# Local attention and gated feed-forward of two layers in one loop of 32 iterations

### Which function is being tuned?

```python
def _layer(x, wqkv, qs, ksc, wo, lg, lb, w1, b1, w2, b2):
    b, n, _ = x.shape
    h = shift_token(x)
    qkv = h @ wqkv
    q, k, v = jnp.split(qkv, 3, axis=-1)
    to_heads = lambda t: t.reshape(b, n, HEADS, DIM_HEAD).transpose(0, 2, 1, 3)
    q, k, v = (to_heads(q), to_heads(k), to_heads(v))
    q = l2norm(q) * qs
    k = l2norm(k) * ksc
    q, k = rotary_xpos(q, k)
    o = local_attention(q, k, v)
    o = o.transpose(0, 2, 1, 3).reshape(b, n, INNER)
    x = x + o @ wo
    h = shift_token(x)
    mu = h.mean(-1, keepdims=True)
    var = h.var(-1, keepdims=True)
    h = (h - mu) / jnp.sqrt(var + 1e-05) * lg + lb
    h = h @ w1 + b1
    a, g = jnp.split(h, 2, axis=-1)
    h = a * jax.nn.gelu(g, approximate=False)
    x = x + h @ w2 + b2
    return x
for l in range(DEPTH):
    x = _layer(x, wqkv[l], q_scale[l], k_scale[l], wo[l], ln_g[l], ln_b[l], w1[l], b1[l], w2[l], b2[l])
```

### What was edited?

The four stages become one, whose loop runs over 32 groups, 16 of each layer, with no break between the layers. In iteration n, each engine works in a fixed order on parts of up to five groups: the rows of group n are shifted, queries and keys made for group n-1, attention done for group n-2, feed-forward for n-3 and its projection for n-4. The orders are written out below for each engine. PSUM banks are shared by all parts, and `after_last` names the last reader that a bank waits for. The shift of the rows by one, which was a matmul with a shift matrix and a copy in the attention, is a DMA in both parts. The eleven root operations stand in one place, `refine_root`, on VectorE. Row normalisation of the feed-forward goes from ScalarE to GpSimd. The weights of both layers are loaded at the start of the stage, and the loop is unrolled.

```diff
-        NEWTON = 11
-        def window_attention(lyr):
+        def local_layers():
+
+            TOTAL = DEPTH * GROUPS
+            QK_RING, SQ_RING, TB_RING, VA_RING = 6, 2, 2, 3
...
+                QK = [PS[:, b:b + 2, :].rearrange("p b c -> p (b c)") for b in (0, 0, 4, 2)]
+                QKT = [PS[:, b:b + 2, :].rearrange("p b c -> p (b c)") for b in (0, 2, 4, 6)]
+                SC = [PS[:, b, :].rearrange("p (n k) -> p n k", k=SEQ) for b in (0, 3, 2, 3)]
+                PTP = [PS[:, b, :] for b in (4, 6, 7, 2)]
+                V = [PS[:, b, :] for b in (6, 6, 5, 2)]
+                AV = [[PS[:, b + s, 0:4 * SEQ].rearrange("p (c q) -> p c q", c=4) for s in range(2)] for b in (4, 4, 6, 2)]
+                YP = [PS[:, b, 0:D] for b in (3, 4, 6, 7)]
+                GP = [PS[:, b, :] for b in (4, 3, 2)]
+                AP = [PS[:, b, :] for b in (5, 7, 6)]
+                HT, HT2, OP = (PS[:, b, :] for b in (0, 4, 7))
...
+                        def normalise_heads(t, m):
+                            k = T * m + t
+                            after(pool, "rx", m)
+                            after(pool, "sm", m, t)
+                            q = qk[k % QK_RING][:, :].rearrange("p (n d) -> p n d", d=HEAD_DIM)
+                            r = root[m % 2][:, 2 * HEADS * t:2 * HEADS * (t + 1)].unsqueeze(2).to_broadcast(
+                                [P, 2 * HEADS, HEAD_DIM])
+                            nc.gpsimd.tensor_tensor(q, q, r, ALU.mult).then_inc(at["kn"], 1)
...
+                        def step(n):
+                            if live(n - 2):
+                                add_rotated(1, n - 2)
+                            if live(n - 3):
+                                deviations(n - 3)
+                                normalise_rows(n - 3)
+                            if live(n - 2):
+                                add_rotated(2, n - 2)
+                                add_rotated(3, n - 2)
+                                normalise_heads(0, n - 2)
+                                normalise_heads(1, n - 2)
+                                normalise_heads(2, n - 2)
+                                normalise_heads(3, n - 2)
...
+                        def refine_root(m):
+                            s, y = ss[m % 2][:, :, :].rearrange("p t n -> p (t n)"), root[m % 2][:, :]
+                            after(dve, "n2", m, T - 1)
+                            after(dve, "kn", m - 2, T - 1)
+                            nc.vector.scalar_tensor_tensor(s, s, 1e-24, s, ALU.max, ALU.max).then_inc(at["rt"], 1)
+                            after(dve, "rt", m, 0)
+                            nc.vector.tensor_scalar(y.bitcast(I32), s.bitcast(I32), -0.5, RSQRT_SEED, ALU.mult, ALU.add
+                                                    ).then_inc(at["rt"], 1)
+                            for k in range(3):
+                                after(dve, "rt", m, 3 * k + 1)
+                                nc.vector.scalar_tensor_tensor(tmp[:, :], y, -0.5, y, ALU.mult, ALU.mult).then_inc(at["rt"], 1)
+                                after(dve, "rt", m, 3 * k + 2)
+                                nc.vector.tensor_tensor(tmp[:, :], tmp[:, :], s, ALU.mult).then_inc(at["rt"], 1)
+                                after(dve, "rt", m, 3 * k + 3)
+                                nc.vector.scalar_tensor_tensor(y, tmp[:, :], 1.5, y, ALU.add, ALU.mult
+                                                               ).then_inc(at["rx"] if k == 2 else at["rt"], 1)
...
+                        def step(n):
+                            if live(n - 2):
+                                rotate_own(2, n - 2)
+                                sum_squares(2, n - 2)
+                            if live(n - 3):
+                                statistics(n - 3)
+                                moments(n - 3)
+                            if live(n - 2):
+                                rotate_other(2, n - 2)
+                                rotate_own(3, n - 2)
+                                sum_squares(3, n - 2)
+                            if live(n - 4):
+                                add_ffn(n - 4)
+                            if live(n - 2):
+                                rotate_other(3, n - 2)
+                                refine_root(n - 2)
+                            if live(n - 1):
+                                rotate_own(0, n - 1)
+                                rotate_other(0, n - 1)
+                                sum_squares(0, n - 1)
+                            if live(n - 3):
+                                gated(0, n - 3)
+                                gated(1, n - 3)
+                                gated(2, n - 3)
+                            if live(n - 2):
+                                maxima(0, n - 2)
+                                subtract(0, n - 2)
+                                maxima(1, n - 2)
+                                denominators(0, n - 2)
+                                reciprocals(0, n - 2)
...
+                        def gates(m):
+                            after(act, "G", m)
+                            after(act, "u", m - 1, NHC - 1)
+                            for k, (_, n) in enumerate(HID_CHUNKS):
+                                op = nc.scalar.activation(gl[k][0:n, :], GP[k][0:n, :], ACT.Gelu,
+                                                          bias=column(f"F3_{layer(m)}_b1", NHC + k)[0:n])
+                            op.then_inc(at["gl"], 1)
...
+                        def step(n):
+                            if live(n - 2):
+                                squares(3, n - 2)
...
+                            if live(n - 3):
+                                gates(n - 3)
+                            if live(n - 2):
+                                copy_heads(0, n - 2)
+                                copy_heads(1, n - 2)
+                                copy_heads(2, n - 2)
+                                exponentials(0, n - 2)
+                                copy_heads(3, n - 2)
+                                exponentials(1, n - 2)
...
+                        def queries_and_keys(t, m):
+                            after(pe, "hTc", m)
+                            weights_here(m, "wqkv", 16)
+                            after_last(pe, m, (
+                                (("hTc", 0, 0),),
+                                (("sb", 0, 1), ("ot", 0, 0)),
+                                (("Y", 1, 1),),
+                                (("oc", 3, 1),),)[t])
+                            after_last(pe, m, (
+                                (("ot", 1, 1),),
+                                (("Tc", 0, 1), ("ot", 0, 0)),
+                                (("oc", 1, 1),),
+                                (("oc", 3, 1),),)[t])
+                            for j in range(2):
+                                op = nc.tensor.matmul(QK[t][:, j * INNER:(j + 1) * INNER], hT1[m % 2][:, t * P:(t + 1) * P],
+                                                      wqkv[layer(m)][:, j * INNER:(j + 1) * INNER], start=True, stop=True)
+                            op.then_inc(at["QK"], 1)
...
+                        def transpose_heads(t, m):
+                            k = T * m + t
+                            after(pe, "kn", m, t)
+                            after_last(pe, m, (
+                                (("ot", 0, -1), ("ot", 1, 0)),
+                                (("gl", 0, 1), ("ot", 3, 0)),
+                                (("gl", 0, 1), ("ot", 2, 0)),
+                                (("u", 2, 1), ("Vc", 1, 0)),)[t])
+                            after_last(pe, m, (
+                                (("ot", 0, -1), ("ot", 1, 0)),
+                                (("gl", 0, 1), ("ot", 3, 0)),
+                                (("u", 0, 1), ("Vc", 2, 0)),
+                                (("u", 1, 1),),)[t])
...
+                        def gate_inputs(m):
+                            after(pe, "hTf", m)
+                            weights_here(m, "ffn", 32)
+                            after_last(pe, m, (("hTf", 0, 0),))
+                            after_last(pe, m, (("ot", 3, -1), ("oc", 3, 0)))
+                            for k, (first, n) in enumerate(HID_CHUNKS):
+                                op = nc.tensor.matmul(GP[k][0:n, :], w1[layer(m)][:, HID + first:HID + first + n], hT2[:, :],
+                                                      start=True, stop=True)
+                            op.then_inc(at["G"], 1)
...
+                        def step(n):
+                            if live(n - 4):
+                                project_ffn(n - 4)
+                            if live(n - 1):
+                                transpose_rows(n - 1)
+                            if live(n - 2):
+                                values(1, n - 2)
+                            if live(n - 1):
+                                queries_and_keys(0, n - 1)
```

(197 more changed lines are left out.)

715 lines of the change are left out of this document (289 added, 426 removed).

### What did one profiled run look like?

How to read it: one execution, slowest core, us unless ns; L and a number is a source line. 1 busy time by engine, 2 the same in 40 slices (tenths; PEclk the granted TensorE clock), 3 DMA queues, 4 the chain that set the end, 5 groups by cost and what they waited for, 6 DMA issues and landing times. The chain is left out here.

```text
span 2657.2 us, 77152 instructions
## 1 busy us (share of the span) xinstructions
PE 2316.4 (87%) x29773; PEld 1628.9 (61%) x29773; DVE 1963.7 (74%) x4950; ACT 1627.9 (61%) x3044; POOL 1339.2 (50%) x1338
## 2 busy tenths in 40 slices
PE   3888899999999699966899999969868999999699
PEld 2666677777777477742566666646525666666465
DVE  4899988889888557765888888734458888887344
ACT  2888888888888467742555555544335555555443
POOL 4677643333433157764666666621046666666321
PEclk9999999999999899987999999989989999999899
DMA  3000110100000000000000000011100000000121
GB/s 118 18 19 18 34 34 27 34 18 19 18 15 14 9 22 18 22 12 10 2 1 0 0 0 0 2 26 31 28 9 1 1 0 0 0 1 2 25 63 48
DMA packets 58932, 47.91 MB, mean 18 GB/s; under 512 B 36000, under 2 KB 45344, under 8 KB 58400
## 3 DMA queue, kind: packets, MB, share of 16 engines
q1 hardware_dynamic: 58656, 44.10, 6.0%
HBM read 31.57 MB, written 4.19 MB: 13 GB/s over the span
## 5 line engine op out<-in xcount | busy, mean ns | idle before, releaser
L1831 POOL TENSOR_TENSOR wa_qk<-wa_qk,wa_tb 128x1024 f32<-128x1024 f32 x128 | 302.2, 2361 | 50.1 <-DVE wa_tb L1902 49.7
L2005 PE MATMUL PS<-wa_wqkv,hT 128*128 128x512 f32 x512 | 263.9, 641 | 70.4 <-ACT hT L1949 35.6
L1826 POOL TENSOR_TENSOR wa_qk<-wa_qk,wa_y 128x1024 f32<-128x1024 f32 x128 | 243.6, 1903 | 158.9 <-DVE wa_y L1854 158.9
L683 DVE TENSOR_REDUCE sa_nmx<-PS 128x16 f32<-128x1024 f32 x192 | 228.4, 1217 | 31.1 <-PE PS L1026 30.5
L1815 POOL TENSOR_TENSOR h<-h,wa_rden 128x512 f32<-128x512 f32 x128 | 133.6, 1044 | 223.9 <-DVE wa_rden L1888 223.9
L1897 DVE TENSOR_TENSOR wa_qk<-PS,wa_own_tab 128x1024 f32<-128x1024 f32 x128 | 156.7, 1224 | 83.4 <-ACT wa_sq L1927 80.0
L1927 ACT ACTIVATE wa_sq<-PS 128x1024 f32<-128x1024 f32 x128 | 131.0, 1023 | 126.4 <-PE PS L2005 126.4
L1063 PE MATMUL PS<-ident,Y 128*128 128x128 f32 x1536 | 200.0, 279 | 3.2 <-ACT Y L896 2.6
L854 ACT ACTIVATE Y<-PS 128x1024 f32<-128x1024 f32 x192 | 187.3, 1019 | 14.2 <-PE PS L1063 13.7
L1941 ACT ACTIVATE wa_oT<-PS 128x256 f32<-128x256 f32 x256 | 84.4, 381 | 173.5 <-PE PS L2033 173.5
L2005 PEld LDWEIGHTS PS<-wa_wqkv,hT 128*128 128x128 f32 x512 | 94.2, 200 | 156.8 <-issue 125.1
(11 more groups left out here) (306 smaller groups left out, 5959.4 us busy)
## 6 DMA issues: line engine op xcount, KB each, us to landing
sa_cg<-ctx_t SPq DMA_DIRECT2D x48, 256.0 KB, 3.0
sa_mraw<-mask_batch_t SPq DMA_DIRECT2D x32, 128.0 KB, 2.8
dl_cg<-ctx_t SPq DMA_DIRECT2D x16, 256.0 KB, 2.7
gf_hs<-Y SPq DMA_DIRECT2D x32, 128.0 KB
y_rows<-gf_xo SPq DMA_DIRECT2D x16, 256.0 KB, 2.3
gf_hs<-Y SPq DMA_DIRECT2D x64, 63.0 KB
wa_wqkv<-weights SPq DMA_DIRECT2D x2, 768.0 KB, 4.2
early<-weights SPq DMA_DIRECT2D x1, 1365.0 KB, 5.9
```

Source lines behind the costliest of these rows:

```text
L683: nc.vector.tensor_reduce(nmx[u][:, :, :].rearrange("p r n -> p (r n)"), SC[u].rearrange("p (n k) -> p n k", k=SEQ), op=ALU.max, axis=AX, ...
L1826: nc.gpsimd.tensor_tensor(q, q, r, ALU.mult).then_inc(wa["qkn"], 1)
L1831: nc.gpsimd.tensor_tensor(q, q, tb[k % 2][:, :], ALU.add).then_inc(wa["sum"], 1)
L2005: op = nc.tensor.matmul(QK[:, j * INNER:(j + 1) * INNER], hT[k // T % 2][:, t * P:(t + 1) * P], wqkv[:, j * INNER:(j + 1) * INNER], start= ...
```

### How long did it take before?

| | |
|---|---|
| time, median of 3 runs | 2659.22 us (2658.6 to 2660.7) |
| time of the profiled execution | 2658.96 us |
| its span | 2657.2 us |
| mean granted TensorE clock | 0.97 |
| busy: PE, DVE, ACT, POOL | 87%, 74%, 61%, 50% |
| instructions | 77152 |

### Faster or slower?

Change in run time: -1.4%.

The kernel with the change takes 2621.63 us in the median of 4 runs (2619.63 to 2624.39), against 2659.18 us in 4 runs of the kernel before: a ratio of 0.9859, 95% interval 0.9842 to 0.9876. It is 1.4% faster, 38 us, where 107 to 114 were forecast. The profiled execution took 2619.88 us, with a span of 2618.1 us.

The account below looks back on a forecast made before the run. TensorE was taken to set the pace, with losses at stage edges. 32 x 41.5 + 50 = 1378 us replaces 1485, a gain of about 107; with the likeliest outcome somewhat better, 2545 us, 2500 to 2605 in 8 of 10 cases.

Parts of the forecast that it names:

- the sum: Merged loop: 32 iterations of 41.5 us plus 50 us make 1378 us in place of 1485, a gain of about 107.
- What bounds the kernel: Old four stages: TensorE sets the pace inside, busy 93.32 of 100 us in attention; about 180 us is filling, draining, edges.
- The 50 us estimated for one fill and one drain: Merged stage: three of four edges go; the one fill and one drain kept cost 50 us.
- Where the old stages begin: Kernel before: four stages run from about 1172 us to the span's end, some 1485 us; TensorE idle 1180 to 1200.
- The iteration of 41.5 us: Merged loop: one iteration comes near 41.5 us, against 40.7 us by matmul counts for attention (32.3) and feed-forward (8.4).
- the cover of the root: Merged iteration: TensorE has some 6 us of feed-forward matmuls to cover the roots and GpSimd's first scaling.
- The 425 ns: Root block: time taken per root operation, so eleven take at most 4.7 us ahead of GpSimd's scaling of four tiles.
- Table loads: ScalarE, each iteration: Gelu and Exp alternate, adding two table loads of 1283 ns, for which ScalarE has slack.
- The danger named: Loop from last query-key matmul back to the next is uncovered: 46.5 us an iteration, about 2710 us; slower given 0.06.
- The last step of the forecast: Whole kernel: likeliest outcome put somewhat better than the gain of about 107 us, at 2545 us.

### Why was the prediction right on the direction and wrong on the size?

The forecast was 2545 us (2500 to 2605); 2621.63 was measured. The main cause is the length of the iteration: 43.09 us instead of the forecast 41.5. On the loop that sets it lay two delays that the sum did not have. Two small root operations on VectorE stood still behind GpSimd's additions: with the root's operations reading at most one operand from SBUF, at the same place in VectorE's order, the kernel took 2545.5 us instead of 2621.6. And VectorE's statistics waited for a DMA: with that wait alone taken away it took 2553.3 us, and with both edits 2464.5.

- **What bounds the kernel: right.** TensorE sets the pace within the old stages, and their edges leave it idle. Of 1465 us, 152 were fills, drains and edges; one loop for all needs 49. The 50 us estimated for one fill and one drain held, and so did the direction.
- **Where the old stages begin: wrong by 20 us.** The prediction counted them from about 1172 us, and took TensorE's silence from 1180 to 1200 us as the first stage's start. The timeline of the kernel before shows VectorE ending the decoder layer at 1191, and the first weight load, a DMA, at 1192:

```profile
1190.13 1.11 DVE L1480 TENSOR_SCALAR Y<-X,dl_mvt,dl_rst 128x128 f32<-128x128 f32 x4 [1.42 <-POOL dl_rst L1386]
1192.46 0.33 SPq L128 DMA_DIRECT2D wa_wqkv<-weights  x1
```

An idle TensorE was taken for the edge of a stage, and 1485 us should have been 1465.
- **The iteration of 41.5 us: mis-sized by 1.6 us, or 51 us in 32.** The step that failed was the cover of the root: the prediction bounded the eleven operations by eleven times 425 ns, 4.7 us, and let some 6 us of TensorE's feed-forward matmuls cover them together with GpSimd's first scaling. The root took 6.5 us, because its first two operations waited for GpSimd's additions: 1.84 and 2.24 us in place of 0.2. The nine others took 2.3 together. Behind the root stand two rotations of 1.2 us that TensorE's transposes also wait for, so that TensorE waited 2.4 us in most iterations. With GpSimd's additions cut to 64 columns, and the root untouched, the two operations took 216 and 282 ns and the kernel 2543.0 us, so they are not slow by themselves; it takes GpSimd's work beside them. About 1.0 of the 1.6 us goes with TensorE's lower clock, for which the sum had no term: the quick iterations took 42.1 us, and most of the others some 43.65.
- **The 425 ns was itself a mean that held this stall.** In the kernel before, the row stands for 96 operations of one form. By the timeline, 67 of them took 0.21 to 0.23 us and 29 took 0.83 to 0.91. Here is one of the long ones beside GpSimd's scaling of the probabilities, and the next of the same form with GpSimd idle:

```profile
1425.44 1.09 POOL L1815 TENSOR_TENSOR h<-h,wa_rden 128x512 f32<-128x512 f32 x1 [3.32 <-DVE wa_rden L1888]
1425.77 0.83 DVE L1854 SCALAR_TENSOR_TENSOR wa_y<-wa_t,wa_y 128x64 f32<-128x64 f32 x1
...
1429.45 0.21 DVE L1854 SCALAR_TENSOR_TENSOR wa_y<-wa_t,wa_y 128x64 f32<-128x64 f32 x1
```

The long one ends at 1426.60, GpSimd's at 1426.53. Read as a cost of the operation, 425 ns was taken along as a bound to a place where GpSimd has longer work.
- **A second wait that was missed.** The statistics of the feed-forward stand early in VectorE's order and wait 1.6 us for the DMA of the rows that the attention has just finished; the rotations of the last tiles and the root stand behind them. Fetching those rows from the layers' entry instead gave 2553.3 us, a gain of 68 against the 76 of the shorter root, and TensorE's wait of 1.0 us in the mean for GpSimd's normalised rows went with it; that kernel computes on other rows, so it measures the wait and is no remedy. Both edits together gave 2464.5, with iterations of 38.2 us and TensorE busy 97%.
- **Table loads: right.** ScalarE has slack for them; without the loads the kernel took 2612.5 us, 9 less.
- **The danger named was near, but another loop came out uncovered.** The loop from the last query-key matmul through squares, roots, four scalings, softmax and output projection was given as the way to a slower kernel, at 46.5 us an iteration. The loop in the trace shares its root, softmax and output projection. But it goes from the last residual addition through the DMA of the feed-forward's rows and VectorE's statistics to the root, and from there through the PSUM bank that the next group's first rotation has to read before TensorE transposes into it. The iteration took 43.09 us in the mean.

Together: 107 us by the sum, less 20 for the wrong start, less 51 for the longer iteration, leaves 36; 38 were measured. The last step of the forecast, from the 2552 us of the sum to 2545, had no term at all. The range was too narrow for a schedule in which every engine has a fixed order.

The traces show the stall as a wait of whole instructions. VectorE's operation ends within 0.1 us of GpSimd's. The Trainium skill says the same in "SBUF — State Buffer", section "Who interferes with whom": a VectorE instruction with two SBUF inputs contends with a GpSimd instruction that reads SBUF, a tensor_scalar in a two-port mode does too, and whichever issues first keeps the shared ports for the whole instruction. The traces agree for the first operation, which reads SBUF twice: it took 1.84 us during additions of 2.35 us. The second, a tensor_scalar from SBUF to SBUF, took 2.24; in which mode it ran the trace does not show. With the first one's result and the second one's input in PSUM, both took 0.22 us while the same additions ran.

### What carries over to other kernels?

When small VectorE operations on SBUF tensors lie on the critical loop, look at what GpSimd does at that moment, and not only at their mean durations where they stood before: in the old order GpSimd was idle beside most of them, so they looked cheap, and the mean of 425 ns hid the ones that stood still. A PSUM bank that happens to be free takes one operand out of SBUF; here that made the kernel 76 us faster. When stages are merged, the sum of the old units (here 41 us) is neither a floor nor a promise. It is no floor, as the old attention unit kept TensorE busy 93 of 100 us, and with both delays gone an iteration took 38.2 us at 97%. It is no promise, as the fixed order of each engine makes a loop through all parts; add up that loop, with its DMA and the PSUM banks it shares, before counting on the sum.

### What was not expected of the hardware?

TensorE's clock fell and rose within an iteration, after short waits. In the iteration from 1301 us, after the wait of 2.41 us, the second tile's transposes took almost twice as long (1.97 us) as in the next iteration (1.09), where the same wait stood before them. Timeline of the kernel after, both iterations:

```profile
1314.93 1.06 PE L2281 MATMUL PS<-ident,lo_qk 128*128 128x128 f32 x8 [2.41 <-DVE lo_tb L1980]
1316.42 1.97 PE L2281 MATMUL PS<-ident,lo_qk 128*128 128x128 f32 x8 [0.42 <-POOL lo_qk L1893]
...
1358.56 1.07 PE L2281 MATMUL PS<-ident,lo_qk 128*128 128x128 f32 x8 [2.41 <-DVE lo_tb L1980]
1360.04 1.09 PE L2281 MATMUL PS<-ident,lo_qk 128*128 128x128 f32 x8 [0.42 <-POOL lo_qk L1893]
```

```profile
1314.90:1320.20 5.30, 4.85 (x49) 4.01 (x49) 2.98 (x4) 2.05 (x2) 5.30 (x4) 0.68 0.01 3
1320.20:1324.90 4.70, 4.70 (x89) 3.88 (x83) 2.59 (x4) 3.48 (x4) 2.20 (x1) 1.00 0.00 0
1358.50:1362.30 3.80, 3.33 (x49) 2.79 (x49) 3.01 (x4) 2.05 (x2) 3.80 (x3) 1.00 0.00 0
```

The granted clock (third number from the end) was 0.68 in the mean of the first stretch, between 1.2 and 2.4 GHz, and full in the same place of the next iteration. Such an iteration is some 43.65 us long instead of 42.1, and 19 of 31 were at least 43.3 us. With the shorter root alone, quick and slow iterations went on (39.6 and 41.05 us, mean clock 0.97 from 1300 to 2350 us), and with the earlier DMA alone too, the slow ones rarer (40.4 and 41.9 us, 0.99). With both the clock was 1.00 there. The quick iterations got 2.5, 1.7 and, with both, 3.9 us shorter, a little less than the sum. So the 13 us by which the two edits together gained more than the sum of their gains lie, as far as the traces tell, in the slow iterations that went; no run changed the clock alone. Which of two equal waits is followed by the lower clock stays open.
